# Expert weights of a routed layer fetched by SyncE instead of GpSimd, and 50 products of constants left out

## The edit

The weights of an expert tile are fetched by SyncE with an ordinary transfer of 128 consecutive rows; the first row's number is loaded from SBUF into a register. The table of rows for each partition becomes one row number for each tile, with one instruction less on VectorE. The first four fetches are issued ahead of the wait for the scatter, instead of by GpSimd behind the scatter; a later one waits only until the tile that last used its buffer is done. The 50 products are left out.

```diff
-        w_in = [cfg["pool_dma"](f"L2f_w_in_{n}") for n in range(W_RING)]
+        w_in = [sem(f"w_in_{n}_") for n in range(W_RING)]
@@ sync
                 if follow is not None:
                     follow.load(sp)
+
+                def fetch_weights(s):
+                    row = sp.value_load(first_row[0:1, s:s + 1], min_val=0, max_val=(E - 1) * P)
+                    sp.dma_start(w_e[:, s % W_RING, :], w["w_e"][bass.ds(row, P)]).then_inc(w_in[s % W_RING], 16)
+
+                sp.wait_ge(table, 5)
+                for s in range(W_RING):
+                    fetch_weights(s)
                 sp.wait_ge(scattered, 16 * TOP * NT)
                 for n in range(LOADS):
...
+                for s in range(W_RING, SPARE):
+                    sp.wait_ge(y_full, FIRST + s - W_RING + 1)
+                    fetch_weights(s)
                 for r in range(Y_RING):
                     sp.wait_ge(y_stored[r], 32 * stores_of[r])
@@ gpsimd
-                def fetch_weights(s):
-                    pool.indirect_dma_start(w_e[:, s % W_RING, :], None, w["w_e"],
-                                            bass.IndirectOffsetOnAxis(ap=rows_u[:, s:s + 1], axis=0)).then_inc(w_in[s % W_RING], 16)
-
-                pool.wait_ge(table, 6)
-                for s in range(W_RING):
-                    fetch_weights(s)
...
-                    if s + W_RING < SPARE:
-                        pool.wait_ge(y_full, FIRST + s + 1)
-                        fetch_weights(s + W_RING)
@@ vector
                 dve.wait_ge(table, 4)
-                dve.tensor_scalar(rows_f[:, 2], rows_f[:, 1], tables[:, E + E * E + SPARE:E + E * E + SPARE + 1], None,
-                                  ALU.add).then_inc(table, 1)
-                dve.wait_ge(table, 5)
-                dve.tensor_copy(rows_u[:], rows_f[:, 2]).then_inc(table, 1)
+                dve.tensor_copy(first_row[:], rows_f[:, 1]).then_inc(table, 1)
@@ tensor
                 def turn(n):
                     s = n - FIRST
-                    if s == 0:
-                        keep_clock(pe, const, ps[:, 4 + n % 2, :], 50)
                     pe.wait_ge(slots_in[s // LOAD_PART], 16)
```

More of the change, by code:

```diff
@@ L2098, in ffn_routed_experts @@
         passed = sb("passed", [P, SPARE, E])
-        rows_f = sb("rows_f", [P, 3, SPARE])
-        rows_u = sb("rows_u", [P, SPARE], U32)
+        rows_f = sb("rows_f", [P, 2, SPARE])
+        first_row = sb("first_row", [P, SPARE], I32)
         zeros = sb("zeros", [P, WIDE])
```

## The program it belongs to

```python
TOP_K = 2
def _ffn(x, gw, uw, dw):
    return jax.nn.silu(x @ gw.T) * (x @ uw.T) @ dw.T
# x (2048 tokens, 128); gate_w (8, 128)
# expert_gate, expert_up (8, 352, 128); expert_down (8, 128, 352)
# shared_gate, shared_up (352, 128); shared_down (128, 352)
```

## The kernel as it stood

| what | value |
|---|---|
| time, median of 3 runs | 2802.39 us (2800.43 to 2806.69) |
| profiled execution, span | 2873.4 us |
| granted TensorE clock, mean over the span | 0.914 |
| TensorE busy over the span | 2368.7 us (82%) |
| GpSimd busy over the span | 743.4 us (26%) |
| TensorE busy between 1862 and 1986 us | 82.87 of 124 us |
| TensorE busy between 1986 and 2100 us (expert tiles) | 99.72 of 114 us |
| GpSimd busy between 1986 and 2100 us | 62.06 of 114 us |

### Profiler output for the unedited kernel

One profiled execution on the slowest core, in us unless ns is written; L12 is line 12 of the kernel. 1 busy time (PEld: TensorE's weight loads), 2 busy tenths in 40 slices (PEclk: granted clock), 3 DMA queues, 4 the chain that ended last, 5 costly groups with the idle time before them and its releaser, 6 DMA issues. The chain is left out here.

```text
span 2873.4 us, 50064 instructions
## 1 busy us (share of the span) xinstructions
PE 2368.7 (82%) x16598; PEld 1519.1 (53%) x16645; DVE 1611.7 (56%) x5026; ACT 1333.5 (46%) x3199; POOL 743.4 (26%) x1017
## 2 busy tenths in 40 slices
PE   6979888778987688853859999867859998899989
PEld 4634444745554244432646666556747775455553
DVE  4757772146666678732036665542347775777730
ACT  3735552135553255544327767321226665355442
POOL 0123212444434222102543332233521112222100
PEclk9979998979998699976779999978979999899999
DMA  2022225120000222230430000253420000322200
GB/s 75 2 75 85 85 67 171 37 73 31 30 31 1 74 85 84 67 94 18 103 67 1 2 1 1 89 96 107 133 68 2 1 2 20 101 70 76 61 18 15
DMA packets 130797, 159.35 MB, mean 55 GB/s; under 512 B 22881, under 2 KB 93034, under 8 KB 129411
## 3 DMA queue, kind: packets, MB, share of 16 engines
q1 hardware_dynamic: 114964, 131.84, 15.8%
q0 software_dynamic: 12976, 23.22, 3.1%
q10 hardware_dynamic: 2624, 1.32, 0.3%
HBM read 119.87 MB, written 37.74 MB: 55 GB/s over the span
## 5 line engine op out<-in xcount | busy, mean ns | idle before, releaser
L719 DVE CUSTOM_DVE_ANT_0 L3x_ps_ring<-L3x_ps_ring,L3x_mask_q 128x512 f32<-128x512 f32 x256 | 173.9, 709 | 62.3 <-PE L3x_ps_ring L968 48.7
L722 DVE TENSOR_REDUCE L0x_mx<-L0x_ps_ring 128x1 f32<-128x512 f32 x256 | 166.4, 686 | 57.2 <-PE L0x_ps_ring L968 56.3
L861 ACT ACTIVATE L3x_p_ring<-L3x_ps_t 128x1024 f32<-128x1024 f32 x128 | 131.0, 1025 | 140.3 <-PE L3x_ps_t L1005 140.2
L722 DVE TENSOR_REDUCE L1x_mx<-L1x_ps_ring 128x1 f32<-128x512 f32 x256 | 165.7, 685 | 45.6 <-PE L1x_ps_ring L968 44.6
L861 ACT ACTIVATE L1x_p_ring<-L1x_ps_t 128x1024 f32<-128x1024 f32 x128 | 130.4, 1025 | 104.4 <-PE L1x_ps_t L998 103.6
L861 ACT ACTIVATE L0x_p_ring<-L0x_ps_t 128x1024 f32<-128x1024 f32 x128 | 130.5, 1026 | 93.8 <-PE L0x_ps_t L998 93.3
L1381 ACT ACTIVATE L2a_probs<-L2a_ps_s,L2a_top 128x256 f32<-128x256 f32 x256 | 117.8, 472 | 79.4 <-DVE L2a_top L1331 79.4
L998 PE MATMUL L3x_ps_t<-L3x_q_stack,L3x_k_stack 128*128 128x256 bf16 x512 | 120.0, 275 | 5.5 <-ACT L3x_p_ring L861 5.4
L1381 ACT ACTIVATE L3a_probs<-L3a_ps_s,L3a_top 128x128 f32<-128x128 f32 (+1 forms) x256 | 104.0, 422 | 39.0 <-DVE L3a_top L1327 36.8
L1005 PE MATMUL L3x_ps_t<-L3x_mask_k,const_ident_bf 128*128 128x256 bf16 x512 | 119.4, 274 | 0.0
L968 PE MATMUL L0x_ps_ring<-L0x_k_stack,L0x_q_stack 125*128 125x512 bf16 x256 | 99.3, 413 | 22.1 <-DVE L0x_mx L722 16.5
(11 more groups left out here) (720 smaller groups left out, 6300.2 us busy)
## 6 DMA issues: line engine op xcount, KB each, us to landing
L0x_k_stack<-L0x_k_dram SPq DMA_DIRECT2D x96, 96.0 KB
L1x_k_stack<-L1x_k_dram SPq DMA_DIRECT2D x96, 96.0 KB
L3x_k_stack<-L3x_k_dram SPq DMA_DIRECT2D x96, 96.0 KB
L0f_w<-L0f_in_w SPq DMA_DIRECT2D x32, 256.0 KB
L1a_rk_wide<-L1a_rk_dram SPq DMA_DIRECT2D x8, 1024.0 KB, 4.7
L1f_w<-L1f_in_w SPq DMA_DIRECT2D x32, 256.0 KB
kept_x<-ctxT SPq DMA_DIRECT2D x24, 256.0 KB, 3.5
L0x_q_stack<-L0x_q_dram SPq DMA_DIRECT2D x96, 48.0 KB
```

Of the source, the lines that this page charges most:

```text
L719: dve.tensor_tensor_reduce(bank, bank, mask_q[:, qt, :], 1.0, 2 * MASKED, ALU.add, ALU.max, accum_out=mx[:, qt, h:h + 1]).then_inc(took_se ...
L722: dve.tensor_reduce(mx[:, qt, h:h + 1], bank, AX, ALU.max).then_inc(took_sem(n), 1)
L861: act.activation(pr, pt, ACT.Exp, scale=scale).then_inc(exp_done.sem, 1)
```

## Forecast, written ahead of the run

TensorE was taken to set the pace around the change. Gains of 10.7 us (products) and 9.9 us (waits for weights) summed to 20.6 us, taking 2802.4 to about 2782 us, range 2772 to 2791 us.

## Timing with the edit

Run time stayed within half a per cent, down by 0.3%.

The kernel after takes 2793.76 us (median; 2786.43 to 2802.24), the kernel before 2802.38 us (2791.16 to 2808.67) beside it. The ratio is 0.997, with a 95% interval from 0.9962 to 0.9979: a gain of about 8.6 us (5.9 to 10.6 us by the interval) where about 20 us were forecast.

What follows compares the result with a forecast made beforehand.

Steps and rivals of the forecast that it cites:

- The products: Between shared tiles and first transposes: the 50 products stand in TensorE's chain and cover no wait; 10.7 us counted as gained.
- The weights' waits in the tiles: In the expert tiles: TensorE's five waits for weights, 9.9 us, counted as gained with SyncE fetching.
- The fetches out of the rows' way: Ahead of the expert tiles: with the first four fetches before the scatter's end, rows should land earlier still; no size given.
- the stalls beside the shared tiles: Beside the shared tiles: VectorE's and ScalarE's stalls may shift by some microseconds with the transfers.
- The slower kernel named as the strongest rival: In expert tiles: SyncE's fetches land late, clock halves for half the tiles; about 2838 us; chance of slower 0.05.

## Review

### Why the prediction was wrong

The direction was right, the size was not: 20.6 us were forecast and about 8.6 us came. The main cause of the gain is when the first four sets of weights are fetched. Put back behind the scatter and ahead of the rows' loads, in the otherwise unchanged kernel after, they cost all of it (2803.35 us against 2793.76 us; 3.7 us of that is SyncE's own issuing of the four); moved early alone, with the products left out too and all later fetches left to GpSimd, they gave 6.5 us (2795.24 us against 2801.74 us). Fetched early, they leave the DMA engines to the sorted rows, for which TensorE waits: from the last scatter to the first transposes the kernel before takes 12.5 us and the kernel after 7.6 us.

**The products, 10.7 us counted as gained: gained nothing.** The prediction argued that the sorted rows had landed before the products began. That was true in the one profiled execution it read, and false in an ordinary one. Left out alone, the products changed nothing (2803.38 us against 2802.8 us before); put back into the kernel after, they changed nothing either (2795.01 us, 0.9971 of the kernel before, where the kernel after has 0.997). A second profile of the kernel before shows why: the products end at 1924.15 us, and the first transposes wait for the rows until 1933.10 us. The products filled a wait that the scatter and the rows' loads set, and in the kernel without them this wait is 20.2 us instead of 9.0 us. The chain there is GpSimd's 32 scatters, then SyncE's loads, then TensorE; the shared tiles and the products lie beside it.

**The weights' waits in the tiles, 9.9 us counted as gained: these were 0.2 us.** In the second profile of the kernel before, TensorE waited 0.2 us for weights. GpSimd's three transfers a tile, about 3.9 us, did fit into a tile of 4.15 us. In the first profile the fetches did stand behind late stores: GpSimd waited 4.4 us ahead of a store, from 2016.9 to 2021.3 us, the next fetch went out at 2023.87 us, and TensorE waited 3.0 us for weights until 2028.30 us. But in these tiles ScalarE too stood still with no releaser named, for 15.9 us in seven pieces, and the second profile has none of these pauses. That the pauses made the stores late is likely, and not shown. What remained to gain is small: from the first to the last down product the kernel before took 90.7 us, and all three kernels with every fetch on SyncE took 89.5 us. That is 1.2 us, and the two kernels that keep GpSimd's later fetches without the products (91.1 and 91.6 us) agree. The times alone don't separate this piece, since the intervals of the kernel after (0.9962 to 0.9979 of the kernel before) and of the one with only the first four fetches early (0.9963 to 0.9984) overlap.

**The fetches out of the rows' way: named, but not counted.** The prediction said the rows should land earlier, and put no number on it, because the rows seemed to be early already. Here lay the gain. In the second profile of the kernel before, four sets of weights of 557 KB go out in the same microseconds as the rows, and the rows need 10.2 us from issue to the first transposes, with the DMA engines full (share 0.99 between 1923 and 1933 us); in the kernel after 5.4 us. From the last scatter to the first transposes the stretch shrank from 12.5 to 7.6 us, that is by 4.9 us. With 0.5 us ahead of it, 0.8 us in the first tile, 1.2 us in the other tiles and 0.1 us behind them, the layer is 7.5 us shorter (198.6 to 191.1 us), within the interval of the measured 8.6 us.

The Trainium skill, page "DMA: Bandwidth & Descriptors", section "Queues, rings and completion order", says that each DMA engine takes turns between the queues that have work for it, packet by packet. The trace agrees as far as it goes: with GpSimd's and SyncE's transfers under way together, the rows took 10.2 us instead of 5.4 us. It doesn't show the turns themselves, and two queues are not needed for a delay: with the same four sets ahead of the rows in SyncE's own queue, the rows took 8.1 us.

**The step that failed under all this** is the trust in one profiled execution. It spans 2873.4 us where the timed median was 2802.39 us, and the difference was shown in the table and not asked about. Of the 66 us that it has over the second profile, 38.7 us lie in this very layer (237.3 against 198.6 us). Beside the shared tiles ScalarE stood still for 45.8 us with no releaser named in the kernel (VectorE and TensorE had such pauses too), so these tiles ended at about 1975.7 us, some 8.7 us after the DMA engines had fallen silent (share 0.04 between 1967 and 1968 us). That same trace could have shown the ordinary order: its undisturbed shared tiles come every 3.9 us (1966.4 to 1970.3 us). The eight began at 1896.4 us, so even 6 us each would have ended them at about 1944.4 us, and the last scatter started at 1947.9 us. In the second profile the eight took 43.7 us, 5.5 us each, with the router's work between them. The prediction had a sentence that the stalls beside the shared tiles might shift by some microseconds; they came to tens of microseconds, and decided which of two things came last.

What made the engines pause in that execution was not found; no other profile taken here has it.

**The slower kernel named as the strongest rival did not come.** SyncE's fetches land in 3.7 us (median of the kernel after), far inside the ring's three tiles, and the granted clock is 1.00, the 2.4 GHz level, from the second tile on.

### What to carry to other kernels

Before pricing a wait, set the profiled span beside the timed median; where the profile is longer by more than the effect in question, find the stretch that is longer, and work out what would come last without its stalls. Work that fills a wait gives nothing when it is removed, and one trace doesn't show this if an engine was late in that one execution. Transfers that are needed later than another, and can be issued at any time, are best moved out of the stretch in which the urgent one is under way: here that alone gave 6.5 of the 8.6 us.

### What was not expected of the hardware

The products were there to keep TensorE's clock up (`keep_clock`), and they did not keep it up through the first expert tile. The kernel after with the products put back waits just 3.8 us behind them; its windows of that wait and of the first expert tile (columns: stretch, length, busy us of TensorE, its weight loads, VectorE, ScalarE and GpSimd, granted clock, DMA share, GB/s):

```profile
1916.00:1920.00 4.00, 0.33 (x2) 0.00 (x0) 0.00 (x0) 0.00 (x0) 0.00 (x0) 1.00 1.01 254
1920.00:1928.00 8.00, 7.80 (x31) 6.16 (x32) 2.45 (x8) 2.96 (x8) 0.00 (x0) 0.79 1.05 254
...
1921.00:1922.00 1.00, 0.93 (x2) 0.84 (x3) 0.00 (x0) 0.38 (x1) 0.00 (x0) 0.50 1.20 292
```

The granted clock is still 1.00 (the 2.4 GHz level) in the wait. It falls to 0.50 (the 1.2 GHz level) when TensorE is already at work on the first tile, for a mean of 0.79; in the kernel after, which idles for 14.6 us, it is 0.50 ahead of the tile and has a mean of 0.78 between 1923 and 1930 us. The first tile took 7.8 us in the one and 8.0 us in the other, and in the kernel before it took 8.8 us with the products and 8.4 us without. So no gain from the 50 products shows, neither in the tile nor in the time (2795.01 us with them, 2793.76 us without).
